# The weight chunks' multiply by the reciprocal: from VectorE to GpSimd in the attention slots

### What does this kernel compute?

```python
def fp4_quant_dequant(x):
    xb = x.reshape(shape[:-1] + (shape[-1] // BLOCK, BLOCK))      # BLOCK = 16
    scale = jnp.max(jnp.abs(xb), axis=-1, keepdims=True) / 6.0
    scale = jnp.maximum(scale, jnp.float32(1e-12))
    xn = xb / scale
    idx = jnp.searchsorted(_MID, jnp.abs(xn))
    q = _GRID[idx] * jnp.sign(xn) * scale
    return q.reshape(shape)

xn = _layernorm(x, axis=-1)
x = x + attention(xn, Wqkv, bqkv, Wproj, bproj, mapping) + ffn(xn, w_gate, w_up, w_down)
# ffn: fp4_linear(silu(fp4_linear(xn, w_gate)) * fp4_linear(xn, w_up), w_down)
```

### Which lines change?

In the slots the divide of a chunk goes to GpSimd: that of a slot's first chunk (where there are two) behind the gathers of keys and values, that of its last chunk at the end of the slot's GpSimd work. The reciprocals get two buffers. ScalarE's conversion waits for GpSimd's semaphore, and for its own earlier conversion. On VectorE the rounding and the rescale of the last slot's chunk move from before the attention output to behind it. The 11 chunks before the slots stay on VectorE.

```diff
--- before.py
+++ after.py
@@ -76,6 +76,16 @@
 
 def slot_chunks(j):
     return list(range(CHUNK_END[j - 1] if j else NPRO, CHUNK_END[j]))
+
+
+BY_POOL = [c for j in range(NTT) for c in slot_chunks(j)]
+
+
+def nth(c):
+
+    if c in BY_POOL:
+        return BY_POOL.index(c)
+    return c - sum(1 for b in BY_POOL if b < c)
 
 
 MORE = [("kt", 1, hp) for hp in range(HP)] + [("v", 1, kt, oc) for kt in range(4) for oc in range(2)]
@@ -260,8 +270,8 @@
 
     FREE = rr.at
     wam = rr.place("wam", [128, 64], F32)
-    wrc = rr.place("wrc", [128, 64], F32)
-    xam, xrc = wam, wrc
+    wrc = [rr.place(f"wrc{i}", [128, 64], F32) for i in range(2)]
+    xam, xrc = wam, wrc[0]
     xsc = [rr.place(f"xsc{i}", [128, 64], F32) for i in range(2)]
     mhalf = rr.place("mhalf", [128, 1], F32)
     xst = [rr.place(f"xst{i}", [128, 14], F32) for i in range(2)]
@@ -329,8 +339,8 @@
         pv_pe, pv_eps, pv_rcp, pv_ev = [mksem("pv_" + n) for n in ("pe", "eps", "rcp", "ev")]
 
         w_ld = [mksem(f"w_ld{i}") for i in range(3)]
-        w_am, w_sc, w_rc, w_v, w_k, w_vh, w_rnd, w_out = [
-            mksem("w_" + n) for n in ("am", "sc", "rc", "v", "k", "vh", "rnd", "out")]
+        w_am, w_sc, w_rc, w_v, w_vp, w_k, w_vh, w_rnd, w_out = [
+            mksem("w_" + n) for n in ("am", "sc", "rc", "v", "vp", "k", "vh", "rnd", "out")]
         w_tr = [mksem(f"w_tr{i}") for i in range(2)]
         wd_tr = mksem("wd_tr")
 
@@ -521,6 +531,12 @@
                     ln_p.inc(pool.tensor_tensor(o[:, 0:1], o[:, 2:3], mhalf[:], ALU.pow))
                     pool.wait_ge(ln_p.h, n + 1)
                     ln_rs.inc(pool.tensor_scalar(o[:, 1:2], mv[:, 12:13], o[:, 0:1], -1.0, ALU.mult, ALU.mult))
+
+                def w_divide(c):
+                    cw = CHUNKS[c][3]
+                    wr = blocks(wrow[c % 3][:, 0:cw])
+                    pool.wait_ge(w_rc.h, c + 1)
+                    w_vp.inc(pool.tensor_tensor(wr, wr, spread(wrc[c % 2][:, 0:cw // 16], cw // 16), ALU.mult))
 
                 def x_scale(t):
                     mv, o = xst[t % 2], xr[t % 2]
@@ -594,6 +610,9 @@
                         if j >= 1:
                             pool.wait_ge(pv_pe.h, j)
                         gather_v(j + 1)
+                    now = [c for c in slot_chunks(j) if c in BY_POOL]
+                    if len(now) == 2:
+                        w_divide(now[0])
                     if j < 2:
                         for e in normed_in(j):
                             norm_scale(e)
@@ -602,6 +621,8 @@
                     if j >= 2:
                         for e in normed_in(j):
                             norm_scale(e)
+                    if now:
+                        w_divide(now[-1])
                     if j == NTT - 4:
                         x_scale(0)
                     if j == NTT - 2:
@@ -846,7 +867,9 @@
                 def quant(c):
 
                     cw = CHUNKS[c][3]
-                    act.wait_ge(w_v.h, c + 1)
+                    act.wait_ge((w_vp if c in BY_POOL else w_v).h, nth(c) + 1)
+                    if c >= 1:
+                        act.wait_ge(w_vh.h, c)
                     w_k.inc(act.activation(wki[:, 0:cw], wrow[c % 3][:, 0:cw], AF.Copy, scale=QS14, bias=-0.5))
                     act.wait_ge(w_k.h, c + 1)
                     if c >= 2:
@@ -1104,13 +1127,15 @@
                 def w_recip(c):
                     nb = CHUNKS[c][3] // 16
                     dve.wait_ge(w_sc.h, c + 1)
-                    w_rc.inc(dve.reciprocal(wrc[:, 0:nb], wsc[c % 2][:, 0:nb]))
+                    if c - 2 in BY_POOL:
+                        dve.wait_ge(w_vp.h, nth(c - 2) + 1)
+                    w_rc.inc(dve.reciprocal(wrc[c % 2][:, 0:nb], wsc[c % 2][:, 0:nb]))
 
                 def w_divide(c):
                     cw = CHUNKS[c][3]
                     wr = blocks(wrow[c % 3][:, 0:cw])
                     dve.wait_ge(w_rc.h, c + 1)
-                    w_v.inc(dve.tensor_tensor(wr, wr, spread(wrc[:, 0:cw // 16], cw // 16), ALU.mult))
+                    w_v.inc(dve.tensor_tensor(wr, wr, spread(wrc[c % 2][:, 0:cw // 16], cw // 16), ALU.mult))
 
                 def w_round(c):
                     b = wc[c % 2][:, 0:CHUNKS[c][3]]
@@ -1268,18 +1293,19 @@
                         score_sub(j)
                     if now:
                         w_scale(now[0])
-                        w_round(now[0] - 1)
                     if j >= 1:
                         weight_sum(j - 1)
                     if now:
                         w_recip(now[0])
-                        w_rescale(now[0] - 1)
                     if j >= 1:
                         weight_recip(j - 1)
-                    if now:
+                    if now and now[0] not in BY_POOL:
                         w_divide(now[0])
                     if j >= 1:
                         attend_out(j - 1)
+                    if now:
+                        w_round(now[0] - 1)
+                        w_rescale(now[0] - 1)
                     for e in normed_in(j):
                         norm_stats(e)
                     if len(now) == 2:
@@ -1291,7 +1317,8 @@
                         w_scale(now[1])
                         w_rescale(now[0])
                         w_recip(now[1])
-                        w_divide(now[1])
+                        if now[1] not in BY_POOL:
+                            w_divide(now[1])
                     if j < NTT and now and now[-1] == NCH - 1:
                         left = True
                     elif left:
@@ -1302,6 +1329,7 @@
                         x_stats(0)
                         x_aggr(0)
                     if j == NTT - 3:
+                        dve.wait_ge(w_vp.h, sum(1 for c in BY_POOL if c < CHUNK_END[j]))
                         x_pre(0)
                     if j == NTT - 2:
                         x_stats(1)
@@ -1309,6 +1337,7 @@
                     if j == NTT - 1:
                         x_round(0)
                         x_rescale(0)
+                        dve.wait_ge(w_vp.h, len(BY_POOL))
                         x_pre(1)
                     if j == NTT:
                         x_round(1)
```

### Where does the old version spend its time?

The page is one execution under the profiler, slowest core; times in us unless marked ns, Lnnn a source line. Parts: engine busy times, 40 slices in busy tenths (PEclk is TensorE's granted clock), DMA queues, the critical chain, the costliest instruction groups (busy, mean ns, idle before and its releaser), DMA issues.

```text
span 1534.2 us, 26956 instructions; the slowest of 8 cores (1523.5 to 1534.2 us)
## 1 busy us (share of the span) xinstructions
PE 1336.5 (87%) x9169; PEld 701.5 (46%) x9169; DVE 1177.8 (77%) x1505; ACT 862.8 (56%) x1114; POOL 387.1 (25%) x421
## 2 busy tenths in 40 slices
PE   1652798887788768699999999999999999999997
PEld 0322455555555534344444444444444444444443
DVE  4537887999999995488877877777777777778755
ACT  3534777777777755355455455555555555555542
POOL 5324444555555330011111111121111111111100
PEclk9966899999999989899999999999999999999999
DMA  8969467979999865935454444464454453454433
GB/s 204 215 172 227 155 213 208 236 221 206 224 226 237 213 155 135 193 90 138 94 111 119 102 106 116 104 109 111 104 112 108 105 120 99 108 119 98 99 82 97
DMA packets 251582, 225.96 MB, mean 147 GB/s; under 512 B 202932, under 2 KB 206644, under 8 KB 251192
## 3 DMA queue, kind: packets, MB, share of 16 engines
q1 hardware_dynamic: 222880, 140.02, 38.4%
q0 software_dynamic: 20640, 63.06, 19.5%
q10 hardware_dynamic: 7928, 21.17, 4.0%
HBM read 139.76 MB, written 44.08 MB: 120 GB/s over the span
## 4 chain that ended last, share of the span: by engine, by line
PE 64%; issue 10%; ACT 8%; DMA 8%; DVE 5%; SPq 2%; POOL 1%; ACTq 1%; DVEq 0%; POOLq 0%
PE acc L839 19%; PE psPV L820 19%; PE psS L811 14%; PE psT L811 5%; DMA Wv_sb<-Wqkv 3%; PE acc L686 2%; SPq L435 2%; ACT wki L850 2%; PE acc L672 2%; DMA xgk<-xin,xidx 1%; PE acc L740 1%; ACT po L935 1%; DVE atk L1183 1%; PE acc L659 1%; ACT wc L854 1%
## 5 line engine op out<-in xcount | busy, mean ns | idle before, releaser
L820 PE MATMUL psPV<-wuT,xqT 128*128 128x512 bf16 (+1 forms) x1536 | 335.6, 361 | 0.0
L839 PE MATMUL acc<-wdT,hqT 128*128 128x512 bf16 x1408 | 317.3, 382 | 17.0 <-DMA hqT<-hc 15.3
L811 PE MATMUL psS<-wgT,xqT 128*128 128x512 bf16 x1024 | 241.9, 379 | 0.0
L820 PEld LDWEIGHTS psPV<-wuT,xqT 128*128 128x128 bf16 x1536 | 150.3, 98 | 153.9
L839 PEld LDWEIGHTS acc<-wdT,hqT 128*128 128x128 bf16 x1408 | 138.3, 98 | 179.6 <-issue 22.4
L617 POOL DMA_DIRECT2D pp<-xin x32 | 35.1, 1098 | 629.8 <-DMA pp<-partial_dram 629.6
L1082 ACT COPY su<-psPV 128x512 f32<-128x512 f32 (+1 forms) x192 | 106.0, 552 | 151.0 <-PE psPV L820 148.3
L686 PE MATMUL acc<-xnT,Wq_sb 128*128 128x256 bf16 x1024 | 133.9, 296 | 53.3 <-ACT po L935 50.6
L811 PEld LDWEIGHTS psS<-wgT,xqT 128*128 128x128 bf16 x1024 | 100.1, 98 | 120.3
L686 PEld LDWEIGHTS acc<-xnT,Wq_sb 128*128 128x128 bf16 x1024 | 106.9, 106 | 86.2 <-issue 66.8
L1060 ACT ACTIVATE hki<-sg 128x1408 int16<-128x1408 f32 x64 | 87.7, 1371 | 93.6 <-DVE sg L1367 93.6
(11 more groups left out here) (107 smaller groups left out, 1991.8 us busy)
## 6 DMA issues: line engine op xcount, KB each, us to landing
partial_dram<-po ACTq DMA_DIRECT2D x32, 512.0 KB, 5.8
xb<-xin SPq DMA_DIRECT2D x32, 512.0 KB, 4.1
pp<-partial_dram SPq DMA_DIRECT2D x32, 512.0 KB, 3.8
pp<-xin POOLq DMA_DIRECT2D x32, 512.0 KB, 5.7
out<-pp SPq DMA_DIRECT2D x32, 512.0 KB, 2.6
wrow<-wg SPq DMA_DIRECT2D x22, 512.0 KB
wrow<-wu SPq DMA_DIRECT2D x22, 512.0 KB
wrow<-wd SPq DMA_DIRECT2D x16, 512.0 KB
```

Of the source, the lines that this page charges most:

```text
L811: m = pe.matmul(psG[g % 3][:, 0:iw], xqT[t % 2][:, k, :], wgT[half][:, k, i0:i0 + iw], start=(k == 0), stop=(k == NKC - 1))
L820: m = pe.matmul(psV[g % 3][:, 0:iw], xqT[t % 2][:, k, :], wuT[half][:, k, i0:i0 + iw], start=(k == 0), stop=(k == NKC - 1))
L839: m = pe.matmul(psD[oc], hqT[u % 3][:, k, :], wdT[:, HB * half + k, 512 * oc:512 * (oc + 1)], start=(half == 0 and k == 0), stop=(half == ...
```

### What were the times without the change?

| | before |
|---|---|
| time, median of 3 (lowest to highest) | 1534.01 us (1533.52 to 1561.17) |
| the profiled execution: its time, span of its slowest core | 1535.84 us, 1534.2 us |
| busy over the span: TensorE, VectorE, ScalarE, GpSimd | 87%, 77%, 56%, 25% |
| busy from 440 to 500 us: TensorE, VectorE, ScalarE, GpSimd | 50.14, 57.80, 47.30, 33.50 of 60 us |
| slots 8 to 31: starts of the score maximum on VectorE | 262.4 to 578.1 us, 24 of them |

### Faster or slower?

The edit cost 1.4% of the run time.

The changed kernel takes 1555.21 us (median of 4 runs, 1552.33 to 1558.75) against 1533.76 us: 1.014 times the time before, 95% interval 1.012 to 1.016, or 21 us more. The profiled execution's slowest core has a span of 1552.0 us.

What follows compares the result with a forecast made beforehand. VectorE and a loop through ScalarE were taken to bound the attention slots; gain used up, about 25 two-chunk slots 0 to 0.4 us longer add 0 to 10 us, less a little in the last: 1538 us, range 1515 to 1562.

Steps and rivals of the forecast that it cites:

- a rival: Two-chunk slots: first chunk's GpSimd multiply, behind three gathers, collides with VectorE's rescale; 1.2 us each slot, 1565 us; slower: 0.15.
- its sum: Attention slots: gain taken as used up, about 25 two-chunk slots adding 0 to 10 us, less a little last: 1538 us.
- VectorE bounds the slots together with a loop in which the divided chunk passes through ScalarE and back: Attention slots, period 13.86 us: loop from last divide through ScalarE to next divide has 1.10 us slack, so no VectorE-only gain.
- VectorE alone could run a slot in about 11.5 us: Attention slots: two divides of about 1.19 us taken out would let VectorE alone run about 11.5 us; not expected.
- up to 2.3 us would fit into the old slot: GpSimd's multiply in the slots: up to about 2.3 us fits the old period, estimate 2.25 us; each 0.1 us beyond lengthens it.
- 0 to 0.4 us a slot longer: About 25 two-chunk attention slots: each 0 to 0.4 us longer, together 0 to 10 us.
- the 2% that had been given 0.75: Whole kernel: chance 0.75 that its time stays within 2%, against 0.10 faster and 0.15 slower.

### Why the time range held, and why the size of the effect was missed

The forecast was 1538 us and the measured time is 1555.21 us. The range of 1515 to 1562 us held by its width: what made the kernel longer stood in it as a rival, not in its sum.

The main cause of the 21 us is a collision. In the slots (each the work on 128 queries) that have two weight chunks VectorE rounds the chunk left over from the last slot, after ScalarE has converted it. The change puts this short step behind the attention output. There it stands beside GpSimd's multiply of the slot's first chunk and ends only when the multiply has ended. It took 1.5 to 2.5 us instead of 0.4 us where the two meet, 1.13 us in the mean from 280 to 680 us against 0.41 us; with the same order and no multiply on GpSimd it took 0.41 us. With the rounding moved some 2.4 us further down VectorE's order and the rest of the change kept, the kernel took 1.0049 times the time before instead of 1.014: two thirds of the loss. With only the first chunk on GpSimd the same move took the kernel from 1.015 to 1.001. Taking the last chunk's multiply off GpSimd and leaving the collision, on the other hand, gained nothing: 1.015 against 1.014. The later place without any multiply on GpSimd was not run, so what that place gives by itself is not split off.

The Trainium skill, SBUF — State Buffer, "Who interferes with whom", says that VectorE and GpSimd share a pair of SBUF ports, that certain fast modes of VectorE (tensor_scalar among the operations that can enter them) need the pair, and that one engine then blocks the other for its whole instruction. The trace agrees as far as it goes, which is to times and not to ports: the rounding is a tensor_scalar, of 0.37 us for 1024 columns where VectorE's fp32 operations of that width take 1.2 us, and it waited out a multiply of 1.94 us. The trace does not show which of the two asked first: in 144 of the 200 collisions GpSimd's record begins first, in 56 VectorE's (once 458.92 against 459.10), and in all of them it was VectorE that ended late. The block maximum and the norm's statistics beside the same multiply kept their 1.20 and 0.68 us.

Point by point:

- *VectorE bounds the slots together with a loop in which the divided chunk passes through ScalarE and back, so the two divides taken out are not gained.* Right as to the gain, and shown: with the collision mostly gone and all multiplies on GpSimd, slots 13 to 27 took 202.6 us, against 202.1 us before, and VectorE's waits for the scores grew from 38.7 to 67.6 us. That it is this loop which bounds them is read from the waits and was not tested by itself.
- *VectorE alone could run a slot in about 11.5 us, the old 13.86 us less two divides.* Too low. With both divides off VectorE and the rounding moved out of the collision, the only two-chunk slots in which VectorE waited for no other engine (five on the eight cores) took 12.3 us. Subtracting the two divides left out what the order costs: with every divide on VectorE and only the rounding and rescale moved behind the attention output, such a slot was 14.3 us instead of 13.86 us. There steps that need each other's result stand next to each other: in one slot the rescale begins 0.10 us after its rounding has ended, where operations that do not depend on each other overlap by 0.08 us. In the changed kernel such slots took 13.6 to 14.1 us, with 1.5 to 2.0 us of collision in them: the order and the collision used up what VectorE had been spared.
- *GpSimd's multiply: up to 2.3 us would fit into the old slot, priced from below only.* It took 1.93 us in the mean, so the loop had room by this count. The Trainium skill's figure (GPSIMD Engine Reference, section 3.1) had given an estimate of 2.25 us; the measurement is lower.
- *The first chunk's multiply can collide with VectorE's rescale (the step behind the rounding); at 1.2 us in each slot 1565 us.* The mechanism was there, as a rival, and on the wrong operation; the sum put it at nothing. It is the rounding beside it, because its place is where GpSimd ends its gathers and begins the multiply, and a collision costs 1.1 to 2.1 us. (25 slots of 1.2 us make 1564 us.) Leaving it out of the sum is the step that failed.
- *0 to 0.4 us a slot longer, 1538 us.* Mis-sized for that reason: slots 13 to 27 became 10.3 us longer, 0.69 us each, and all slots together 20.1 us; with the rounding out of the collision all slots together were 4.8 us longer. The time fell near the upper end of the range, and inside the 2% that had been given 0.75, which says nothing for the sum.

The rest of the loss, about a third, is not settled. Moving the last chunk's multiply costs something by itself: with only the last chunks on GpSimd the kernel took 1.0064 times the time before (1.0044 to 1.0084), against 1.0004 (0.9976 to 1.0032) with the same order and all divides on VectorE, on another chip; the intervals do not meet. But with the rounding out of the collision, all chunks on GpSimd gave 1.0049 (1.0032 to 1.0066) and only the first chunks 1.001 (0.998 to 1.0041), and these intervals overlap. How a late multiply would act is read from the traces and not shown: ScalarE's conversion waits for GpSimd (2.68 us in one slot), the copies behind it release TensorE later, and VectorE then waited 1.85 us for the scores. A query block behind 3.91 us of that waiting took 5.32 us instead of 3.65 us, at a granted clock of 0.67 in the mean, so in part at the lower of the two levels; but such blocks are in the kernel before too, and with only the last chunks on GpSimd all query matmuls took 133.2 us, against 133.9 us before, so the clock does not explain that run's loss. A run that put the conversion behind the copies took TensorE's wait for them down to 3.2 us, but made VectorE wait 77 us for ScalarE in the slots, against 5 us before, and took 1.0367 times the time before; it leaves the share of the late conversion open.

### What carries over to other kernels?

Work moved to GpSimd is not free for VectorE: look up which of VectorE's operations will stand beside it, and keep the short, fast tensor_scalar operations out of that time; here one such operation lost 1.5 us in the usual collision, more than the 1.19 us of a divide that had been moved. Before counting an engine's freed time as gained, take the loop that passes through the slower engine and ask which third engine waits on its result. And the freed engine's own period need not be the old one less the operations: here it was 12.3 us and not 11.5 us, in part because dependent steps came to stand next to each other.

### What did the runs show of the hardware?

- GpSimd's multiply took 1.94 us for 1024 fp32 columns and 1.50 us for 768, and in the changed kernel was longer in no instance (at most 1.95 us): where it met the rounding, VectorE paid. With the rounding moved further down single multiplies took up to 2.29 us; the cause of that is open.
- VectorE's divides had held GpSimd up before: with both gone its last norm step, a one-column operation, fell from 1.13 to 0.26 us in the mean. With only the first chunks moved it stayed at 1.12 us, with only the last ones moved it was 0.43 us: the divide beside it is the last chunk's. The gather of the values, whose operation is unchanged, fell too, as the groups from 280 to 680 us show, before and after:

```profile
L508 POOL DMA_INDIRECT Vb<-vd,vgi x22 | 37.2, 1692 | 5.9 <-issue 5.7 <-ACT xn L862 0.3
```

```profile
L518 POOL DMA_INDIRECT Vb<-vd,vgi x22 | 20.8, 946 | 5.9 <-issue 3.2 <-DVE wrc L1132 2.4 <-ACT xn L885 0.3
```
